# Identity products on TensorE in the pauses at the stage seams of an eight-stage network kernel

## The chip, the cores and the metric

The kernel runs on all 8 cores of one Trainium2 chip. Cores 0 to 3 are one die, cores 4 to 7 the other. Each core works on its own share of the batch and never talks to another core, so all eight run the same program on other data. A time is the device time in microseconds (us) of the slowest core. On each core TensorE (PE) multiplies matrices out of SBUF into eight PSUM banks, VectorE (DVE) and ScalarE (ACT) read these banks and write SBUF, GpSimd (POOL) works in SBUF alone, and SyncE (SP) mostly issues DMAs. A chain in this text is a row of steps of which each waits for the one before it.

## The reference

Twelve residual steps of a small network, on rows of 128 features, 256 rows to a sequence:

```
x = x + 0.5 * _L0_ffn_ref(_layernorm(x, axis=-1), ...)
x = x + _L0_attn_ref(_layernorm(x, axis=-1), ...)
x = x + 0.5 * _L0_ffn_ref(_layernorm(x, axis=-1), ...)
x = x + 0.5 * _L1_ffn_ref(_layernorm(x, axis=-1), ...)
x = x + _L1_attn_ref(_layernorm(x, axis=-1), ...)
x = x + 0.5 * _L1_ffn_ref(_layernorm(x, axis=-1), ...)
x = x + 0.5 * _L2_ffn_ref(_layernorm(x, axis=-1), ...)
x = x + _L2_attn_ref(_layernorm(x, axis=-1), ...)
x = x + 0.5 * _L2_ffn_ref(_layernorm(x, axis=-1), ...)
x = x + 0.5 * _L3_ffn_ref(_layernorm(x, axis=-1), ...)
x = x + _L3_attn_ref(_layernorm(x, axis=-1), ...)
x = x + 0.5 * _L3_ffn_ref(_layernorm(x, axis=-1), ...)
return x
```

L0's ffn is a product with a matrix of signs, scaled, biased and clipped; its attention is softmax attention of 16 heads with relative positions. L1's ffn picks one of 8 experts (a 128x128 matrix each) for every row; its attention looks at windows of 48 rows and mixes heads. L2's ffn sends every row to 2 of 16 gated experts and a shared one; its attention has one head. L3's ffn is one gated network with 384 hidden features; its attention is a quotient of two products, with no softmax. All of it is in float32, a few operands are bfloat16.

## The kernel before

The twelve steps are run as eight stages, one function call each (`STAGES`, L29): `att0` (with L0's first ffn in it), `ffn1` (with L0's second ffn), `att1`, `ffn1`, `ffn2`, `att2`, `att3` (with L2's second ffn and L3's first), `ffn3`. A stage is one block (`att3` has two), in which every engine has its own instruction list, written out by hand; `Signal` objects are semaphores between the lists. At the end of a block each engine drains, and all engines meet at a barrier; L185, which leaves the stage, adds a second meeting in which POOL clears the semaphores. Nothing of the next stage starts on any engine before both are over. In the profile an engine whose idle time ended with the second meeting is released by "PEq L185" or "POOLq L185", and between the two blocks of `att3` by "PEq L2241".

A core holds a few sequences. `each_turn` (L386) calls a stage's `turn(t, nxt)` for each unit t of the data. Every stage also does the front part of the next one (layer norm, transposed input, routing), by helpers that the lists share: `turn_tokens` and `turn_next` transpose normalised rows with the identity as TensorE's other operand (L368, L396), `expert_product` (L783) multiplies one half of the rows with one of L1's experts (4 products into one bank), `shared_pair` (L501, L502) computes L2's shared expert, and L583 transposes L2's routing weights at the start of the stage that uses them. A product of float32 operands stands in the profile as two matmul records (expert_product's 4 products are x8), a transpose as one.

The places that the change touches, in the order of time:

- The end of `att0`: TensorE transposes the last probabilities (L1898), multiplies them with the values (L1912), and then takes turns with ACT and DVE: L1922, L1929 and L1937 each wait for a copy of what the one before wrote. `ffn1` then begins with products (L783) and folded weights (L761).
- The end of `ffn1` (L801) and the first blocks of `att1` (L2904 scores, L2891 windows, L2916 mixing, L2935 weighing), between which the softmax runs over DVE, POOL and ACT; `att1`'s last outputs (L2947).
- The end of the second `ffn1`: the shared pair, and then L2's routing, a long list of small DVE instructions.
- `ffn2`'s start (L583, L1194, L1197, L1198) and end (L1177); `att2`'s first three units (L368, L1449, L1454, L1462, L1478, L1488) and its end, which again has the shared pair and the routing.
- `att3`'s first block: the start (L583, L2408, L2413, L2414), the turn where the last L2 items end and L3 begins (L2389, L2190, L2185, L396), and its end (L2205). SP and ACT load and store the split operands of L2205 through DRAM in it.

## Time and profile before

| | |
|---|---|
| median of 3 runs | 694.8 us (694.4 to 695.3) |
| the profiled execution's own time | 692.74 us |
| span of its slowest core (core 6) | 690.1 us |
| spans of the eight cores | 686.6 to 690.1 us |
| TensorE, matmul records | 591.3 us busy, 86% |
| TensorE, weight loads | 408.6 us, 59% |
| DVE / ACT / POOL | 442.4 / 294.1 / 234.4 us, 64 / 43 / 34% |
| mean granted TensorE clock, core 6 | 0.936 |

The span is from the first to the last instruction of a core. The profiled execution took 2.6 us more than its slowest span and 2.1 us less than the median. The granted clock is what the chip gave TensorE, as a share of its full 2.4 GHz; in this trace it is 1.00 or 0.50 (1.2 GHz) at any moment, and means between them come from stretches with some of each. Matmul records overlap, and the end of one is modelled, so a run of records takes about 0.2 us more than its number times the distance from start to start.

### The profile page before, as it was taken

To read this page: it belongs to the slowest core of one execution; us is meant where nothing else is said; L and a number is where in the kernel's file an instruction comes from. 1 tells how busy PE (TensorE), PEld (TensorE's weight loads), DVE (VectorE), ACT (ScalarE), POOL (GpSimd) and SP (SyncE) were. 2 spreads that over 40 slices of the span, in tenths; PEclk is the share of its full clock that TensorE was granted. 3 is DMA by queue.
4 is the path that set the end of the run, shared out by engine and by line. 5 is a ranking of instruction groups with operands and counts; after the bars stand their busy time and mean duration, and the time that the engine had idled before them with its cause. 6 is when DMAs were issued, how large, how long until landed. Compare 5 with 4: busy or idle time off the path is not lost. (4 is left out here: it accounts for less than half of the span.)

```text
span 689.1 us, 13635 instructions; the slowest of 8 cores (686.6 to 690.1 us)
## 1 busy us (share of the span) xinstructions
PE 591.3 (86%) x5336; PEld 408.6 (59%) x5336; DVE 442.4 (64%) x1040; ACT 294.1 (43%) x614; POOL 234.4 (34%) x206
## 2 busy tenths in 40 slices
PE   3799999979978999989499987699996698989887
PEld 2676767648767877878355555455553353544444
DVE  6686657736564443636867735666754789788965
ACT  1276766604344335320222333133243584756531
POOL 2323752001021111201323421133236488786640
PEclk9899999968999999999889999699998798999999
DMA  6800120010000000000000000000002332234101
GB/s 203 268 3 20 53 70 3 2 46 2 0 3 2 1 2 2 2 2 1 0 1 0 1 0 0 2 1 0 1 1 80 116 101 94 93 92 119 44 1 30
DMA packets 17374, 25.22 MB, mean 37 GB/s; under 512 B 1904, under 2 KB 13040, under 8 KB 17184
## 3 DMA queue, kind: packets, MB, share of 16 engines
q1 hardware_dynamic: 15472, 23.45, 11.2%
q10 hardware_dynamic: 1840, 0.92, 0.5%
q8 instruction: 42, 0.69, 0.4%
q14 instruction: 20, 0.16, 0.1%
HBM read 20.43 MB, written 3.93 MB: 35 GB/s over the span
## 5 line engine op out<-in xcount | busy, mean ns | idle before, releaser
L2529 POOL TENSOR_TENSOR att_w_fix<-att_miss,att_w 128x512 f32<-128x512 f32 x48 | 65.7, 1383 | 29.2 <-DVE att_w L2486 29.2
L1615 DVE TENSOR_REDUCE att_low<-bank 128x4 f32<-128x1024 f32 x32 | 39.1, 1223 | 29.9 <-PE bank L1884 29.7
L1792 ACT ACTIVATE att_prob<-bank,att_low 128x256 f32<-128x256 f32 x128 | 50.2, 476 | 14.3 <-DVE att_low L1615 11.4
L2205 PE MATMUL bank<-att_q_rows,att_k_rows 72*128 72x256 bf16 x256 | 40.4, 290 | 16.1 <-DVE att_miss L2475 9.7
L2807 POOL TENSOR_TENSOR att_moved<-att_masked,att_low 128x392 f32<-128x392 f32 x16 | 13.5, 842 | 101.9 <-DVE att_low L2738 101.9
L2205 PEld LDWEIGHTS bank<-att_q_rows,att_k_rows 72*128 72x128 bf16 x256 | 22.3, 101 | 37.9 <-issue 14.1
L1878 PE MATMUL bank<-att_k,att_q_heads 64*64 64x256 f32 x512 | 40.2, 389 | 1.4 <-DVE att_q_steps L1573 0.7
L2172 ACT ACTIVATE att_inv<-bank 128x512 f32<-128x512 f32 x64 | 34.8, 598 | 14.2 <-PE bank L2205 14.2
L2343 ACT ACTIVATE att_th<-bank 128x512 f32<-128x512 f32 x24 | 14.3, 597 | 60.4 <-PE bank L2414 53.2
L783 PE MATMUL bank<-wt,ffn_xT 128*128 128x128 f32 x256 | 34.8, 296 | 3.5 <-PEq L185 3.5
L2176 ACT ACTIVATE att_inv<-att_inv 128x512 f32<-128x512 f32 x64 | 37.0, 636 | 0.0
L2628 PE MATMUL bank<-att_w,att_v 128*32 128x256 f32 x256 | 36.3, 408 | 0.8 <-ACT att_oT L2569 0.8
L1898 PE MATMUL bank<-const,att_prob 128*128 128x128 f32 x256 | 36.0, 284 | 1.0 <-DVE att_probT L1609 1.0
L783 PEld LDWEIGHTS bank<-wt,ffn_xT 128*128 128x128 f32 x256 | 32.9, 209 | 4.4 <-issue 4.0
L2628 PE MATMUL bank<-att_w_fix,att_v 128*32 128x256 f32 x192 | 34.3, 388 | 0.9 <-POOL att_w_fix L2529 0.9
L2475 DVE SCALAR_TENSOR_TENSOR att_miss<-bank,att_inv 128x512 f32<-128x512 f32 x48 | 31.3, 680 | 5.2 <-ACT att_inv L2176 5.2
L2947 PE MATMUL bank<-fold_vo,att_aT 128*128 128x128 f32 x256 | 32.0, 286 | 2.4 <-ACT att_aT L2841 0.9
L2250 DVE SCALAR_TENSOR_TENSOR att_hid<-att_th,bank 128x512 f32<-128x512 f32 x24 | 16.4, 683 | 26.3 <-ACT att_th L2343 26.3
L2947 PEld LDWEIGHTS bank<-fold_vo,att_aT 128*128 128x128 f32 x256 | 30.7, 201 | 4.3 <-issue 3.0
L2309 POOL TENSOR_TENSOR att_hid<-att_hid,att_share 128x512 f32<-128x512 f32 x16 | 20.4, 1274 | 37.1 <-DVE att_hid L2252 37.0
L1898 PEld LDWEIGHTS bank<-const,att_prob 128*128 128x128 f32 x256 | 28.3, 144 | 6.2 <-issue 2.6
L801 PE MATMUL bank<-strips,fold_qk 128*128 128x256 f32 x128 | 31.6, 396 | 0.3 <-ACT strip_q L807 0.3
(417 smaller groups left out, 1379.4 us busy)
## 6 DMA issues: line engine op xcount, KB each, us to landing
att_q_rows<-parts_dram SPq DMA_DIRECT2D x48, 96.0 KB
att_k_rows<-parts_dram SPq DMA_DIRECT2D x48, 96.0 KB
parts_dram<-att_parts SPq DMA_DIRECT2D x7, 384.0 KB, 2.6
att_q_again<-att_q_dram SPq DMA_DIRECT2D x8, 256.0 KB
wqkv<-in_L_attn_w_qkv_dram SPq DMA_DIRECT2D x1, 1536.0 KB, 10.3
const<-in_const_dram SPq DMA_DIRECT2D x1, 588.0 KB, 4.0
wd<-in_L_ffn_Wd_dram SPq DMA_DIRECT2D x1, 576.0 KB, 7.7
ffn_raw_int<-in_ffn_w_dram SPq DMA_DIRECT2D x1, 576.0 KB, 3.8
```

Source lines behind the costliest of these rows:

```text
L783: last = pe.matmul(bank[:, k * P:(k + 1) * P], g["ffn_xT"][:, t, k * P:(k + 1) * P], g["wt"][:, WE1 + e, :], start=True, stop=True)
L801: last = pe.matmul(dst[:, m * S:(m + 1) * S], g["fold_qk"][:, 2 * w + m, :], g["strips"][:, t % 2, :, KEYS - 16:KEYS], start=True, stop=True)
L1615: dve.tensor_reduce(low[:, u % 2, :], unit_b[u % 2].rearrange("p half two c -> p (half two) c"), AX.X, ALU.max, negate=True).then_inc(low_ ...
L1792: last = act.activation(prob[:, u % 2, two, half, :], unit_b[u % 2][:, half, two, :], ACT.Exp, bias=low[:, u % 2, 2 * half + two:2 * half ...
L1878: pe.matmul(unit_b[u % 2][cols, half, two, :], q_heads[rows, t % 2, 4 * u + 2 * two + m, :, :].rearrange("p h i -> p (h i)"), k[rows, t % ...
L1898: last = pe.transpose(flip_b[two][:, (2 * j + half) * P:(2 * j + half + 1) * P], prob[:, u % 2, two, half, j * P:(j + 1) * P], c("ident"))
L2172: act.activation(inv[:, n % 4, :], den_b[n % DEN][:, :], ACT.Ln).then_inc(logged.sem, 1)
L2176: act.activation(inv[:, n % 4, :], inv[:, n % 4, :], ACT.Exp, scale=-1.0).then_inc(inverted.sem, 1)
L2205: last = pe.matmul(banks[e][:, j * S:(j + 1) * S], k_rows[:, kind, 2 * p + e, j * P:(j + 1) * P], q_rows[:, kind, 2 * p + e, :], start=Tru ...
L2529: pool.tensor_tensor(flat(w_fix[:, place % 4]), miss[:, n % 4, :], flat(w[:, n % 6]), ALU.mult).then_inc(w_pool.sem, 1)
L2628: last = pe.matmul(o_b[32 * grp:32 * grp + 32, 0:S], v[:, t % 2, j, at:at + 32], src, start=(m == 0 and j == 0 and term == 0), stop=(m == ...
L2947: last = pe.matmul(out_ps[:, k * P:(k + 1) * P], aT[:, h, k * P:(k + 1) * P], g["fold_vo"][:, h, :], start=(h == 0), stop=(h == H - 1))
```

## The change

A helper `idle_products(pe, g, dst, n)` writes n products of the identity with itself into the first 128 columns of a bank. It is called at 28 places of TensorE's list with 136 products in all. The bank it writes is not read before real work overwrites it. Two waits come with it: 32 products wait until DVE has kept a fourth expert's output (`y_kept.at(1, 4)`), and in `att3` the wait for `share_ready` stands one swap and two steps earlier. No other engine's list changes.

```diff
+def idle_products(pe, g, dst, n):
+    for _ in range(n):
+        pe.matmul(dst[:, 0:P], g["c"]("ident"), g["c"]("ident"), start=True, stop=True)
...
@@ ffn1, end of the tensor list
                         strip_queries(pe, g, 0, w, fold_b[w % 2]).then_inc(sq_ps.sem, 1)
+                    idle_products(pe, g, misc, 5)
                 if side is not None:
                     pe.wait_ge(y_kept.sem, y_kept.at(1, 3))
                     shared_pair(pe, g, 0)
+                    pe.wait_ge(y_kept.sem, y_kept.at(1, 4))
+                    idle_products(pe, g, g["bank"][6], 32)
@@ ffn2
                 way.turn_weights(pe, 0)
+                idle_products(pe, g, gb[1], 3)
...
                 down(LAST1)
+                idle_products(pe, g, gb[0], 4)
@@ att2
                     if t + 2 < NB:
+                        idle_products(pe, g, free_b, (3, 6)[t])
                         pe.wait_ge(s["xT_ready"].sem, s["xT_ready"].at(t + 1, 1))
...
                         project(t + 2)
+                    idle_products(pe, g, free_b, 2)
                     pe.wait_ge(s["v_ready"].sem, s["v_ready"].at(t, 1))
...
                 turn_tokens(pe, g, ln, turned, s["xT_ps"], 1)
+                idle_products(pe, g, free_b, 3)
                 scores(0)
...
                 shared_pair(pe, g, 0)
+                idle_products(pe, g, probT_b, 10)
@@ att0
+                        if n == NB * UNITS - 2 and two == 0:
+                            idle_products(pe, g, bank[2], 3)
...
                         weigh_values(NB - 1, a, e)
+                idle_products(pe, g, bank[2], 2)
                 to_tokens(NB - 1)
+                idle_products(pe, g, bank[2], 3)
                 to_features(NB - 1)
+                idle_products(pe, g, bank[2], 1)
                 outputs(NB - 1)
+                idle_products(pe, g, bank[2], 5)
@@ att3, first block
                 way.turn_weights(pe, 0)
+                idle_products(pe, g, gate_b[1], 3)
                 for n in range(len(items)):
                     if n == LAST_R1 + 1:
                         down(n - 2)
+                        pe.wait_ge(share_ready.sem, shares[-1])
+                        idle_products(pe, g, share_b[0], 4)
                         swap(pe, 0)
                         down(n - 1)
                         pe.wait_ge(s["swapped"].sem, 1)
                         project(pe, 1)
-                        pe.wait_ge(share_ready.sem, shares[-1])
+                        idle_products(pe, g, share_b[0], 15)
                         turn_next(pe, g, norms[3], share_b[1], plain_ps)
+                        idle_products(pe, g, share_b[0], 2)
...
                 denominators(pe, 0, 1)
+                idle_products(pe, g, share_b[0], 5)
@@ att1
+                        if n == 0:
+                            idle_products(pe, g, q_b[0], 3)
                         if b < B - 1:
                             scores(n + 1)
+                        if n in (1, 2):
+                            idle_products(pe, g, q_b[0], 2 * n)
...
+                        if n == 0:
+                            idle_products(pe, g, q_b[0], 5)
                         if b > 0 or t == 0:
                             mixing(n)
...
                 weigh(BLOCKS - 1)
+                idle_products(pe, g, q_b[0], 2)
                 for k in range(N):
                     outputs(NB - 1, k)
+                idle_products(pe, g, q_b[0], 3)
```

What this does to TensorE's list is shown at two places. The line numbers after the change are 6 to 15 higher; L364 is the helper's product, and its `bank<-const` is the identity on both sides. The first place is the end of `att0`, before:

```order
L1937 MATMUL bank<-wt,att_1_oT 128x128 x2
L471 MATMUL bank<-wt,ffn_xT 128x8 x4
L1898 MATMUL bank<-const,att_1_prob 128x128 x8
L1912 MATMUL bank<-att_1_probT,att_1_v 32x256 x32
L1922 MATMUL bank<-const,att_1_o_rows 128x128 x4
L1929 MATMUL bank<-const,att_1_o_tok 128x128 x2
L1937 MATMUL bank<-wt,att_1_oT 128x128 x2
L1564 UNCONDITIONAL_BRANCH
```

and after:

```order
L1929 MATMUL bank<-att_1_probT,att_1_v 32x256 x32
L364 MATMUL bank<-const 128x128 x2
L1939 MATMUL bank<-const,att_1_o_rows 128x128 x4
L364 MATMUL bank<-const 128x128 x3
L1946 MATMUL bank<-const,att_1_o_tok 128x128 x2
L364 MATMUL bank<-const 128x128
L1954 MATMUL bank<-wt,att_1_oT 128x128 x2
L364 MATMUL bank<-const 128x128 x5
L1579 UNCONDITIONAL_BRANCH
```

Two, three and one products stand ahead of the three steps that wait for a copy, and five ahead of the stage's end (the branch); three more stand within the last but one L1898. The second place is the start of `att2`, before:

```order
L368 MATMUL bank<-const,xn 128x128 x2
L1462 MATMUL bank<-att_7_qk 128x256 x2
L1449 MATMUL bank<-att_7_xT,wt 128x256 x2
L1454 MATMUL bank<-wt,att_7_xT 128x128 x2
L1462 MATMUL bank<-att_7_qk 128x256 x2
L368 MATMUL bank<-const,xn 128x128 x2
L1478 MATMUL bank<-const,att_7_prob 128x128 x4
L1449 MATMUL bank<-att_7_xT,wt 128x256 x2
L1454 MATMUL bank<-wt,att_7_xT 128x128 x2
L1488 MATMUL bank<-att_7_v,att_7_probT 128x128 x4
```

and after:

```order
L364 MATMUL bank<-const 128x128 x3
L1473 MATMUL bank<-att_7_qk 128x256 x2
L1460 MATMUL bank<-att_7_xT,wt 128x256 x2
L1465 MATMUL bank<-wt,att_7_xT 128x128 x2
L1473 MATMUL bank<-att_7_qk 128x256 x2
L364 MATMUL bank<-const 128x128 x3
L374 MATMUL bank<-const,xn 128x128 x2
L1490 MATMUL bank<-const,att_7_prob 128x128 x4
L1460 MATMUL bank<-att_7_xT,wt 128x256 x2
L1465 MATMUL bank<-wt,att_7_xT 128x128 x2
L364 MATMUL bank<-const 128x128 x2
L1501 MATMUL bank<-att_7_v,att_7_probT 128x128 x4
```

Three products stand ahead of the first scores (L1462 before), three ahead of the wait for the third unit's rows (L368 before), and two ahead of the weighing (L1488 before), with no pause of TensorE at the first and the last of these places.

## Rows read from the trace of the kernel before

**Rows 1.** Cores: span and mean granted clock.

```profile
core 2: 686.6 us, clock 0.943
...
core 6: 690.1 us, clock 0.936
```

**Rows 2.** Core 6, stretches: length; busy PE, PEld, DVE, ACT, POOL; clock; DMA.

```profile
138.10:144.90 6.80, 5.97 (x49) 3.67 (x52) 1.73 (x7) 0.59 (x1) 0.00 (x0) 0.50 0.00 0
151.70:158.50 6.80, 6.05 (x34) 5.41 (x34) 2.31 (x11) 1.09 (x2) 3.23 (x3) 0.50 0.39 119
...
196.10:199.50 3.40, 3.36 (x74) 2.77 (x74) 1.81 (x5) 1.00 (x2) 0.84 (x1) 0.50 0.03 5
...
339.40:349.70 10.30, 5.25 (x9) 1.99 (x9) 6.47 (x25) 0.60 (x1) 1.69 (x2) 0.50 0.00 0
...
435.00:441.80 6.80, 6.08 (x20) 4.31 (x20) 4.08 (x19) 0.74 (x2) 0.00 (x0) 0.50 0.00 0
445.30:452.10 6.80, 6.02 (x10) 1.93 (x9) 4.29 (x15) 1.15 (x3) 2.69 (x2) 0.50 0.00 1
527.20:534.00 6.80, 6.03 (x9) 2.67 (x9) 1.12 (x2) 1.70 (x3) 4.63 (x4) 0.50 0.47 145
```

**Rows 3.** The same view, stretches ahead of such falls of the clock.

```profile
134.60:138.10 3.50, 2.11 (x17) 1.87 (x18) 1.84 (x4) 2.32 (x6) 0.00 (x0) 0.99 0.02 5
147.00:151.70 4.70, 1.80 (x10) 1.14 (x10) 1.21 (x3) 0.45 (x2) 0.00 (x0) 1.00 0.00 0
```

**Rows 4.** Timeline, TensorE: start, length, line, names, shape, records; then [idle before, releaser].

```profile
152.45 2.05 PE L783 MATMUL bank<-wt,ffn_xT 128*128 128x128 f32 x8 [2.08 <-PEq L185]
...
165.80 1.16 PE L783 MATMUL bank<-wt,ffn_xT 128*128 128x128 f32 x8
...
321.73 9.18 PE L783 MATMUL bank<-wt,ffn_xT 128*128 128x128 f32 x80
```

**Rows 5.** Timeline, the end of the first attention, and two runs of an earlier turn.

```profile
121.54 1.09 PE L1898 MATMUL bank<-const,att_prob 128*128 128x128 f32 x8
122.57 1.07 PE L1912 MATMUL bank<-att_probT,att_v 128*32 128x256 f32 x16
...
138.01 1.91 PE L1898 MATMUL bank<-const,att_prob 128*128 128x128 f32 x8
...
140.75 5.67 PE L1912 MATMUL bank<-att_probT,att_v 128*32 128x256 f32 x64 [0.83 <-issue]
...
150.41 0.42 DVE L1603 TENSOR_TENSOR x_all<-bank,x_all 128x256 f32<-128x256 f32 x1 [1.70 <-PE bank L1937]
```

**Rows 6.** Timeline, outputs of the second attention, and the start of the two-expert stage.

```profile
305.15 9.01 PE L2947 MATMUL bank<-fold_vo,att_aT 128*128 128x128 f32 x64 [0.92 <-ACT att_aT L2841]
...
342.53 0.22 DVE L577 TENSOR_TENSOR parts<-ffn_open_left,ffn_open_rounded 128x64 f32<-128x64 f32 x1
...
343.67 1.09 PE L583 MATMUL bank<-const,parts 128*128 128x128 f32 x4 [8.78 <-PEq L185]
...
346.07 2.08 PE L1197 MATMUL bank<-ffn_xT,wg 128*128 128x512 f32 x2
...
350.08 1.12 PE L1197 MATMUL bank<-ffn_xT,wg 128*128 128x512 f32 x2
```

**Rows 7.** Timeline, the third attention: its first scores, third unit and end.

```profile
411.34 1.13 PE L1462 MATMUL bank<-att_qk 128*128 128x256 f32 x4
...
424.66 2.00 PE L1449 MATMUL bank<-att_xT,wt 128*128 128x256 f32 x4
...
441.10 1.40 PE L502 MATMUL bank<-ffn_xT,sgu 128*128 128x512 f32 x2
...
443.32 0.23 DVE L577 TENSOR_TENSOR parts<-att_open_left,att_open_rounded 128x64 f32<-128x64 f32 x1
```

**Rows 8.** Timeline, the last DMA issues of the fourth attention's first block, and TensorE behind it.

```profile
542.28 0.65 SPq L2238 DMA_DIRECT2D att_k_rows<-parts_dram  x1
...
543.71 0.60 PE L2205 MATMUL bank<-att_q_rows,att_k_rows 72*128 72x256 bf16 x4 [2.27 <-PEq L2241]
```

2 lines of the change are left out of this document (1 added, 1 removed).

## The prediction

> **What bounds the kernel now.** I read the cores first: core 6 is the slowest, and a core with a little more clock ends 3.5 us earlier [rows 1]. The chain of waits on the page covers only a few per cent of the span, so I asked for TensorE's clock instead, in stretches. Core 6 runs at half clock (0.50, 1.2 GHz) in 13 stretches from the first attention's end to the last stage; seven of them are shown, 3.4 to 10.3 us each [rows 2]. In most of them TensorE is busy nearly throughout, which means that there the others wait for a slow TensorE. Each stands behind a place where TensorE had pauses: ahead of the fall at 151.7 us it was busy 1.80 of 4.70 us [rows 3], and ahead of the one at 339.4 it had been idle since 343.67 - 8.78 = 334.9 [rows 6]. These pauses are the seams: TensorE waits for a copy of its own last result, or for the meeting of all engines. Whatever the products do, they do it by these falls. So the questions are which of the 13 go away, which of these were on the path, and what the products delay.
>
> **The price of a product.** One is two records. In a long run at full clock 72 more records take 9.18 - 1.16 = 8.02 us, 0.111 us each, so a product costs 0.22 us. At half clock eight records take 2.05 us instead of 1.16, 0.11 us more each, so it costs 0.44 us [rows 4].
>
> **What goes faster, if a stretch returns to full clock.** Each term is a run of records at half clock against a run of the same kind at full clock.
> 1. End of the first attention. L1898 x8: 1.91 - 1.09 = 0.8. L1912 at full clock: 16 records in 1.07, of which 0.2 is the tail, so 64 take 3.7, against 5.67: 2.0. Behind it ACT, DVE and TensorE only pass one result on. Sum 2.8 [rows 5].
> 2. Start of the expert stage: two L783 x8 and the L761 x16 between them, each 0.9 longer (2.05 - 1.16) [rows 4]. TensorE is busy 6.05 of 6.80 us there [rows 2]: 2.7.
> 3. Outputs of the second attention: 64 records at 0.111 plus the tail are 7.4, against 9.01: 1.6 [rows 6].
> 4. Start of the two-expert stage. L583: four transposes at half distance, 0.4. L1197: 2.08 - 1.12 = 1.0, its twin L1198 0.9, L1194 some 0.2. One is in part covered by DVE's norm: 2.4 [rows 6].
> 5. Third attention's third unit: L1449 2.00 against 1.13 for L1462, which has the same number and width of records, 0.9; L1454 and L1488 behind it 0.8: 1.7 [rows 7].
> 6. Start of the stage after it (445.3): as 4, though L583 is at full clock already, and part of a second pair is at half: 2.4 [rows 2].
>
> Together 13.6 us. The rest I take at nothing. At 196.1 the softmax of the second attention goes around DVE, POOL and ACT, and TensorE's 3.36 us could at most give back half, 1.7. At 435.0 the products stand ahead of and behind the pauses that matter, so the fall should stay (0 to 0.8). At 527.2 up to 3.2 us of TensorE's time come back, but the block ends with SP, which is still issuing loads at 542.28 while TensorE has been idle for 2.27 us when it is released [rows 8]: a TensorE that is done earlier waits longer there, and then meets the next block at half clock as before. Nothing was put at 172.2, 581.8 and 622.8.
>
> **What the products cost.** Between a result and its copy they lie in a pause that is longer than they are. The 32 take 7.0 us from 334.9, to 341.9, and DVE ends at 342.75 [rows 6]: DVE, not TensorE, sets that meeting, as long as the clock doesn't fall among them. Where they are not covered:
> - Ends of stages. The meeting waits for the last engine. At the first attention's end TensorE ended at 152.45 - 2.08 = 150.37, DVE at 150.83 [rows 4, 5]; with five products TensorE ends at 151.5, 0.65 late. At the third attention's end ten products after 442.50 end at 444.7, DVE at 443.55: 1.15 [rows 7]. The three ends between, with 5, 3 and 4 products, come to 0.5, 0.2 and 0.15 by the same working. Sum 2.65.
> - Start of the third attention. L1462 at 411.34 has no idle time ahead of it [rows 7], so three products cost 0.66 less 0.2 that the tail hides, 0.45; two ahead of L1488, in each of two units, 0.45 each. This is the row's chain, projection to scores to softmax to next rows. Sum 1.35.
>
> The moved wait for `share_ready` costs nothing: ACT's last such copy is done several us before. The new wait for a fourth kept output neither: DVE has kept it before the shared pair ends.
>
> **The sum.** 13.6 - 4.0 = 9.6 us. Two things move it, one each way. At 134.6 TensorE is busy 2.11 of 3.50 us [rows 3], and only three products go in, just ahead of or at the start of this stretch, so on some cores the first fall may stay; as the slowest core counts, I take off half of 2.8. And when everything comes some us earlier, falls without products land elsewhere: the one at 172.2 is 3.4 us of solid TensorE, worth 1.7, and may vanish; others may appear. I add 1.1 for it. That leaves 9.3 us: span 690.1 to 680.8, the execution's own 692.74 to 683.4, and from the median 694.8 to **685.5**.
>
> **Rivals.**
> - *The products don't hold the clock up.* They do nothing useful, multiply zeros and ones, and are the same work as a transpose with the identity. Then all 13 falls stay, and only costs remain: 2.65 at the ends; 1.8 at the third attention (the last pair at half clock, 0.9); the 32 meet the fall at 339.4, 20 done by then and 12 left at 0.44, so they end at 344.7, 1.9 after DVE; three after L583 twice at half clock in a pause of 0.8, 0.4 each. Sum 7.2: 702.0 us. For it: the falls come also where real transposes were part of the work, as at 134.6. Against it: they are issued as plain products. Chance 0.06. The Trainium skill ("TensorE: Matmul & The Clock Gate", Part 4: PE-mode transpose) says that a transpose doesn't count as busy for the clock as a matmul does; by that rule this rival's mechanism would need products with the identity to be treated as transposes, and its time is the one above. No row here separates the two.
> - *A fall comes in spite of the 32.* They are the largest group, and must end by 342.75 to be free. If the clock falls while they run, in one of the cores, the rest costs 0.44 each and the meeting slips by up to 1.9 us, the ten at 442.5 by up to 3.3, and terms 4 and 6 (4.8) are lost. With term 1 lost too, 9.6 - 2.8 - 4.8 - 1.9 - 2.2 is -2.1: 696.9 us, slower. It decides from the point where half of each group runs at half clock. Against: ahead of both groups TensorE has been busy at full clock. Chance 0.04.
> - *The falls move.* Term 1 stays lost in the slowest core, and two unfilled pauses that now just escape are hit, at 1.7 each: 9.6 - 2.8 - 3.4 is 3.4, 691.4 us; with both expert-stage starts (2 and 6) only half gained, 694 us. What speaks for it is how alike the cores are in [rows 1] and how much one fall is worth. Chance 0.14, of which 0.05 within 0.2%.
>
> **How the numbers follow.** The forecast has 0.76. Its own range: all of 13.6, the fall at 172.2 and part of the one at 435.0 on top, less 2.6 of costs, gives 14.3 (680.5); half of the terms lost in the slowest core gives 5 or so (690). To reach 8 in 10 I extend it to a part of the third rival: 680.5 to 691.5. A difference of 0.2% (1.4 us) is about what a measurement of this kernel can tell from none. Faster by more: 0.76 and 0.09 of the third rival, 0.85. Within: 0.05. Slower: 0.06 + 0.04 = 0.10.
>
> **What would show it.** In the cores' view the slowest clock rises from 0.936 to some 0.96. In stretches, full clock at the places of 151.7, 305.3, 339.4, 424.8 and 445.3; still half behind 527, 544 and 581.8. L1912 x64 in 3.7 us and L2947 x64 in 7.4 show terms 1 and 3. In the timeline the last product at a stage's end stands later than the last instruction of DVE or ACT. A span of the part from 520 to 690 that is shorter by over 2 us would show that I was wrong to give nothing there. Unchanged clocks would make the first rival right.

## The result, and the profile after the change

The kernel before took 694.4 us (median of the 5 runs of this comparison, 691.0 to 695.3). The changed kernel took 682.5 and 684.2 us in the quickest two of its five executions; their mean is 0.985 of the mean before, with a 95% interval of 0.982 to 0.988: some 10 us less. The forecast was 685.5 us, 0.987 of the median that it started from (694.8). The profiled execution took 682.52 us. In part of the executions, of every kernel here, two or more cores ran a long stretch, mostly the last attention, at a granted clock of 0.81 and took 5 us or more longer (the median of all five is 688.7); what follows is read from executions, cores and stages that were spared this.

The cores' view answers to [rows 1]: span and mean granted clock (the other three cores: 676.4 to 677.7 us).

```profile
core 0: 680.7 us, clock 0.968
core 1: 674.8 us, clock 0.980
core 2: 679.8 us, clock 0.968
core 3: 675.6 us, clock 0.978
core 4: 679.6 us, clock 0.973
```

The cores were alike before (686.6 to 690.1). Now they differ by 6 us, and the slowest core is one of two (0 and 2) that kept one particular fall of the clock. Core 4, which did not, ends only 1.1 us sooner. The stretches of core 0, as in [rows 2], first those that are at full clock now:

```profile
153.50:160.30 6.80, 6.64 (x68) 6.12 (x69) 4.87 (x18) 2.17 (x4) 3.23 (x3) 1.00 0.35 119
187.50:194.30 6.80, 6.30 (x188) 5.63 (x192) 4.41 (x8) 1.71 (x3) 1.15 (x2) 1.00 0.02 5
304.00:307.40 3.40, 3.40 (x33) 3.40 (x32) 0.00 (x0) 0.00 (x0) 0.00 (x0) 1.00 0.00 0
339.70:350.00 10.30, 9.62 (x37) 5.16 (x38) 8.19 (x21) 3.33 (x6) 3.26 (x3) 1.00 0.00 0
437.70:444.50 6.80, 6.63 (x29) 3.79 (x29) 5.80 (x17) 2.44 (x5) 4.12 (x3) 1.00 0.01 2
527.00:531.40 4.40, 4.06 (x31) 3.21 (x30) 1.99 (x3) 3.09 (x5) 2.19 (x2) 1.00 0.43 132
```

and those that are not:

```profile
138.90:145.70 6.80, 5.97 (x55) 3.44 (x56) 1.73 (x7) 0.59 (x1) 0.00 (x0) 0.50 0.00 0
429.00:432.40 3.40, 3.40 (x17) 3.27 (x16) 1.96 (x9) 0.74 (x2) 0.00 (x0) 0.50 0.02 5
534.80:545.00 10.20, 6.79 (x29) 2.77 (x28) 10.10 (x21) 4.90 (x11) 7.15 (x6) 0.50 0.34 107
572.30:579.20 6.90, 6.32 (x25) 3.11 (x24) 5.69 (x8) 2.64 (x5) 5.43 (x5) 0.51 0.20 58
613.30:616.70 3.40, 3.32 (x14) 1.53 (x15) 3.40 (x6) 1.96 (x4) 2.83 (x3) 0.50 0.47 123
```

Of the 13 stretches at half clock five are left ahead of the last stage's end. Seven of the eight that went lay behind pauses that were filled; the one at 172 did not, and went all the same.

To see where the time went I use the length of each stage, from one release of all engines to the next. The timeline shows such a seam where TensorE's idle time ended with the meeting; core 0 of the changed kernel (the meeting itself is over some 0.15 us before TensorE's first record):

```profile
153.56 1.13 PE L789 MATMUL bank<-wt,ffn_xT 128*128 128x128 f32 x8 [1.58 <-PEq L185]
187.57 0.90 PE L2930 MATMUL bank<-strips,strip_q 128*32 128x49 f32 x64 [0.93 <-PEq L185]
...
534.51 0.76 PE L2226 MATMUL bank<-att_q_rows,att_k_rows 72*128 72x256 bf16 x4 [3.45 <-PEq L2262]
659.41 1.10 PE L1313 MATMUL bank<-ffn_xT,wt 128*128 128x512 f32 x2 [1.73 <-PEq L185]
```

So the expert stage takes 187.57 - 153.56 = 34.0 us. All stages, in us:

| stage | before, core 6 | after, core 0 | after, all cores | forecast change | change, core 6 to core 0 |
|---|---|---|---|---|---|
| first attention | 152.3 | 153.4 | 148.4 to 153.4 | -0.75 | +1.1 |
| expert stage | 37.7 | 34.0 | 34.0 or 35.6 | -3.3 | -3.7 |
| second attention | 125.45 | 124.1 | 124.0 to 124.1 | -1.4 | -1.3 |
| expert stage again | 28.1 | 28.1 | 28.1 to 28.2 | 0 | 0 |
| two-expert stage | 65.0 | 62.7 | 62.7 | -2.25 | -2.3 |
| third attention | 36.1 | 35.25 | 35.2 to 35.4, or 36.9 | +0.8 | -0.9 |
| last attention, first block | 98.9 | 96.75 | 96.3 to 97.6 | -2.4 | -2.2 |
| last attention, second block | 125.1 | 124.9 | 122.1 to 125.1 | 0 | -0.2 |
| last stage | 21.4 | 21.4 | 21.4 | 0 | 0 |

The forecast column groups the prediction's own terms; with its two corrections (half of term 1, and 1.1 for the fall at 172) it adds to -9.3, and the spans differ by 690.1 - 680.7 = 9.4. Two lines don't fit, the first and the third attention, and they offset each other. The table sets two different cores side by side, since the time is that of the slowest; from core 0 to core 0 the change is 688.2 - 680.7 = 7.5 us, and the mean of the eight cores fell by 10.6 (688.37 to 677.73).

The timeline lines that answer to [rows 5 and 6], again of core 0:

```profile
138.49 1.62 PE L1913 MATMUL bank<-const,att_prob 128*128 128x128 f32 x8
...
140.94 5.97 PE L1929 MATMUL bank<-att_probT,att_v 128*32 128x256 f32 x64 [0.83 <-issue]
...
150.70 1.28 PE L364 MATMUL bank<-const 128*128 128x128 f32 x10
150.90 0.42 DVE L1618 TENSOR_TENSOR x_all<-bank,x_all 128x256 f32<-128x256 f32 x1 [1.70 <-PE bank L1954]
...
302.71 7.38 PE L2973 MATMUL bank<-fold_vo,att_aT 128*128 128x128 f32 x64 [0.28 <-ACT att_aT L2867]
...
338.69 0.23 DVE L583 TENSOR_TENSOR parts<-ffn_open_left,ffn_open_rounded 128x64 f32<-128x64 f32 x1
...
339.83 0.63 PE L589 MATMUL bank<-const,parts 128*128 128x128 f32 x4 [1.67 <-PEq L185]
...
341.55 1.12 PE L1206 MATMUL bank<-ffn_xT,wg 128*128 128x512 f32 x2
```

The second attention's 64 output records take 7.38 us instead of 9.01. The routing weights' transposes take 0.63 instead of 1.09, and L1206 1.12 instead of 2.08, with DVE's L583 still the last step ahead of that meeting, so the 32 products in front of it were hidden. But L1929, the values of the first attention (L1912 before), still takes 5.97 us in core 0. In core 1 the same 64 records take 3.66:

```profile
137.16 1.07 PE L1913 MATMUL bank<-const,att_prob 128*128 128x128 f32 x8
...
139.06 3.66 PE L1929 MATMUL bank<-att_probT,att_v 128*32 128x256 f32 x64 [0.83 <-ACT att_probT L1796]
...
149.36 1.13 PE L789 MATMUL bank<-wt,ffn_xT 128*128 128x128 f32 x8 [1.58 <-PEq L185]
```

From the start of L1913 to the first record of the next stage it is 12.20 us in core 1 and 15.07 in core 0 (14.44 in core 6 before): the fall costs 2.87, and the products 0.63 where it stays.

### The profile page after: what moved, and what is told of

Its sections match the earlier page's. It is cut to its first block and busy times, and to the rows that moved or that the text cites. A ratio compares the mean times of both kernels' runs of the same rounds, so it can differ in the third digit from the quotient of the medians.

```text
span 680.7 us, 14178 instructions; the slowest of 8 cores (674.8 to 680.7 us)
## 1 busy us (share of the span) xinstructions
PE 604.7 (89%) x5608; PEld 428.7 (63%) x5608; DVE 442.4 (65%) x1040; ACT 294.2 (43%) x614; POOL 234.6 (34%) x206
## 5 line engine op out<-in xcount | busy, mean ns | idle before, releaser
L1913 PE MATMUL bank<-const,att_prob 128*128 128x128 f32 x256 | 35.7, 282 | 0.3 <-DVE att_probT L1624 0.3
L364 PE MATMUL bank<-const 128*128 128x128 f32 x272 | 35.8, 279 | 0.0
L364 PEld LDWEIGHTS bank<-const 128*128 128x128 f32 x272 | 33.5, 194 | 2.1 <-issue 1.7
L789 PE MATMUL bank<-wt,ffn_xT 128*128 128x128 f32 x256 | 31.5, 278 | 2.5 <-PEq L185 2.5
L2330 POOL TENSOR_TENSOR att_hid<-att_hid,att_share 128x512 f32<-128x512 f32 x16 | 20.4, 1276 | 35.0 <-DVE att_hid L2273 34.9
L2973 PE MATMUL bank<-fold_vo,att_aT 128*128 128x128 f32 x256 | 30.3, 277 | 2.2 <-issue 1.3
L2512 DVE SCALAR_TENSOR_TENSOR att_w<-bank,att_inv 128x512 f32<-128x512 f32 x48 | 31.3, 678 | 0.9 <-PE bank L2226 0.9
L789 PEld LDWEIGHTS bank<-wt,ffn_xT 128*128 128x128 f32 x256 | 29.6, 192 | 3.4 <-issue 2.8
```

The lines of the kernel that those rows point to most:

```text
L364: pe.matmul(dst[:, 0:P], g["c"]("ident"), g["c"]("ident"), start=True, stop=True)
L789: last = pe.matmul(bank[:, k * P:(k + 1) * P], g["ffn_xT"][:, t, k * P:(k + 1) * P], g["wt"][:, WE1 + e, :], start=True, stop=True)
L1913: last = pe.transpose(flip_b[two][:, (2 * j + half) * P:(2 * j + half + 1) * P], prob[:, u % 2, two, half, j * P:(j + 1) * P], c("ident"))
```

## The experiments

In every diff the names are those of the change. "Core n" is a core of the profiled execution.

**1. Transposes in place of products.**

```diff
-    for _ in range(n):
-        pe.matmul(dst[:, 0:P], g["c"]("ident"), g["c"]("ident"), start=True, stop=True)
+    for _ in range(2 * n):
+        pe.transpose(dst[:, 0:P], g["c"]("ident"), g["c"]("ident"))
```

> The edit: every product of the identity with itself becomes two transposes of the identity (a transpose is one record, a product two), at the same places. Theory: what holds the clock is that TensorE has work, of whatever kind, so the transposes hold it as the products did: the execution within 1.5 us of the changed kernel's 682.5, the expert stage 34.0 or 35.6 us long, the two-expert stage 62.7, the third attention 35.2 to 36.9, granted clock of the cores 0.965 to 0.98. Rival: transposes don't hold the clock, and the products did only because they are issued as products. Then the half-clock stretches of the kernel before come back at the expert stage's start (length 37 to 38), at the two-expert stage's start (65 or more) and in the third attention (37 or more), and with the cost of the added work on top the execution takes 697 to 702 us. The Trainium skill (TensorE: Matmul & The Clock Gate, Part 4: PE-mode transpose) says that a transpose doesn't count as busy for the clock as a matmul does; by that rule the rival's time comes out.

Its executions took 692.1 to 713.1 us, each with cores at 0.81, so the expected time was not tested and the stages have to decide. In the profiled one all eight cores are spared up to 522 us: the first attention is 148.6 to 152.8 us, the expert stage 34.0 or 35.5, the second attention 124.0 to 124.1, the two-expert stage 62.65, the third attention 35.1 to 36.8. These are the changed kernel's lengths, to within 0.1 us where a stage has one length only. Cores 4 and 5, which were spared until the last stage, end at 677.8 and 677.6. Stretches of core 4 behind three seams:

```profile
152.50:159.30 6.80, 6.70 (x68) 6.15 (x69) 4.91 (x18) 2.17 (x4) 3.23 (x3) 1.00 0.36 119
...
338.60:345.40 6.80, 6.62 (x29) 3.73 (x29) 5.79 (x17) 2.44 (x5) 1.90 (x2) 1.00 0.00 0
436.50:443.30 6.80, 6.65 (x29) 3.72 (x29) 5.83 (x17) 2.47 (x5) 4.14 (x3) 1.00 0.01 2
```

Full clock in each, so transposes with the identity hold the clock as products do, and the prediction's first rival is gone in both of its forms: the products hold the clock, and even if the chip took them for transposes, they would hold it. The Trainium skill ("TensorE: Matmul & The Clock Gate", Part 4: PE-mode transpose) says that a transpose doesn't count as busy for the clock in the same way; the stretches above don't agree, and the measurement decides here.

**2. The products of the first attention alone.** All other calls of the helper go; the two waits of the change stay.

```diff
-                    idle_products(pe, g, misc, 5)
...
-                    idle_products(pe, g, g["bank"][6], 32)
...
-                idle_products(pe, g, free_b, 3)
...
-                idle_products(pe, g, share_b[0], 5)
```

> The edit: the products of the first attention stay, all the others go. Lengths of the stages in the changed kernel are 34.0 to 35.6 (expert stage), 124.0 (second attention), 28.15, 62.7 (two-expert stage), 35.3 to 36.9 (third attention), 96.3 to 97.6 and 122 to 125 (last attention's two blocks), and in the kernel before 37.5, 125.4, 28.1, 65.0, 36.1, 98.3 to 99.0, 122 to 125. Theory: each group of products works on its own stage. Then the expert stage keeps 34.0 to 35.6, since its start lies behind the five products at the first attention's end, and every later stage is as long as in the kernel before, within 0.4 us: second attention 125.4, two-expert stage 65.0, third attention 36.1, last attention's first block 98.3 to 99.0. The execution is then some 688 to 690 us. Rival: the gains of the later stages come from everything having moved by some us, and not from the products there. Then two or more of them stay shorter by over 1 us, and the execution is 686 us or less.

690.59 us, one execution. The expert stage is 33.5 us in six cores and 35.1 in two: its gain does come from the products of the first attention, and 33.52 against 34.01 is what the five at its own end cost, 0.49. The two-expert stage is back at 64.9 to 65.0 in all cores and the last attention's first block at 98.0 to 99.0, as the theory had it. The second attention is back at 125.4 to 125.7 in four cores, but 124.6 to 124.8 in two, and 123.9 and 124.1 in two more, whose fall came at 185 us, where TensorE was not in the way. Only in three of these four is it the fall that term 3 is about (the 64 output records take 9.0 us in cores 0, 2 and 6, and 7.38 in the other five); in core 3 it is one at 197.6, 13.6 us into the stage. The third attention is 33.6 us in two cores and 35.5 to 37.4 in the rest. So the two-expert stage and the last attention follow their own group in every core. In the second and third attention a core can be lucky without one: what a fall costs depends on where in the stage it lies. The two lucky cores (1 and 3) show the third attention with no products and 3.4 us of half clock; here core 1:

```profile
400.09 0.41 PE L374 MATMUL bank<-const,xn 128*128 128x128 f32 x2 [1.62 <-PEq L185]
...
433.69 0.66 PE L589 MATMUL bank<-const,parts 128*128 128x128 f32 x4 [2.64 <-PEq L185]
```

**3. The third attention without its ten products at the end.**

```diff
                 shared_pair(pe, g, 0)
-                idle_products(pe, g, probT_b, 10)
```

> The edit: the ten products at the third attention's end go. The prediction priced them at 1.15 us of that stage. Theory A (the prediction's working): the stage shrinks by about 1 us, from 35.25 (six cores) and 36.9 (two cores) to 34.1 and 35.8, and the start of the stage behind it falls to half clock again, so that this one grows from 96.3 to 97.6 by 2.4, to 98.3 to 99.5. Theory B: in the changed kernel TensorE's last record of the stage ends at 436.52 and VectorE's meeting instruction at 436.58, so the ten cost nothing: the stage keeps its 35.25 or 36.9, and the one behind it grows by 2.4 all the same. A second rival: they hold nothing either, because the shared pair ahead of them is enough; then no stage changes.

682.64 us, one execution. Cores 0 and 5 have the same 3.4 us at half clock as in the changed kernel, and the stage takes 35.25 and 34.94 us there, against 35.25 and 35.29 with the ten: they cost 0 to 0.35. In the two cores with 6.8 us at half clock it takes 36.2, against 36.9 with them: 0.7. The 1.15 of the forecast is nowhere. In seven cores the block behind grows to 97.9 to 99.4 us; one (core 5) had no fall there and stays at 96.5. So they hold the next stage's start in seven cores of eight, and theory B is right. The timeline of the changed kernel shows why they are free, where [rows 7] had TensorE's pair end at 442.50 and VectorE at 443.55:

```profile
433.27 1.02 PE L508 MATMUL bank<-ffn_xT,sgu 128*128 128x512 f32 x2
...
434.13 2.39 PE L364 MATMUL bank<-const 128*128 128x128 f32 x20
...
436.31 0.22 DVE L583 TENSOR_TENSOR parts<-att_open_left,att_open_rounded 128x64 f32<-128x64 f32 x1
```

The clock is back at 432.4, before the pair. The pair ends at 434.29, 2.24 us before VectorE's last step and not 1.05, and ten products fit into that: they end at 436.52, VectorE at 436.53.

**4. The third attention without its other products.**

```diff
-                        idle_products(pe, g, free_b, (3, 6)[t])
...
-                    idle_products(pe, g, free_b, 2)
...
-                idle_products(pe, g, free_b, 3)
```

> The edit: in the third attention the three products ahead of the first scores, the three and six ahead of the next tokens' transposes, and the two in each unit ahead of the outputs go; the ten at the end stay. The prediction took 1.35 us as their cost and 1.7 us as their gain (the stretch at 424.8), and left the fall at 435.0 where it was. What came is one stretch of 3.4 us (six cores) or 6.8 us (two cores) instead of 10.2. Theory A: the products held the clock through both: without them the stage has 10.2 us of half clock again and is 36.1 us long, as in the kernel before, though the ten at its end are still there. Theory B: the second fall got shorter because everything comes some us earlier, not by the products; then the stage has 3.4 to 6.8 us of half clock without them too and loses only their cost: 33.9 to 35.5 us long.

681.96 us in one of two executions (711.0 in the other). Two stretches of core 0, 10.2 us at half clock:

```profile
407.00:410.40 3.40, 3.37 (x12) 2.99 (x13) 0.15 (x1) 1.99 (x7) 0.00 (x0) 0.51 0.00 0
424.10:430.90 6.80, 6.08 (x22) 4.95 (x23) 3.25 (x15) 0.74 (x2) 0.00 (x0) 0.50 0.00 0
```

Six cores look so and take 36.9 to 37.3 us. That is theory A in the clock: the products there hold it through both stretches, also the one at 435.0, which I had left where it was. The length is over its 36.1, since at 10.2 us of half clock the ten products at the end do cost (36.9 against 36.1 in the kernel before, where the stretches lie elsewhere in the stage). One core (2) has 6.8 us in one stretch and takes 35.6. One (3) happened to fall for 3.4 us only and takes 34.40, against 35.25 for as much half clock with the products: 0.85 is their price on top of the ten. Alone they cost what I had forecast: 34.94 in core 5 of experiment 3 against 33.60 in core 1 of experiment 2 is 1.34, and the ten alone cost 34.40 - 33.60 = 0.8. (Each of the four cases has 3.4 us of half clock, 27 us or so into the stage; the cases with one group alone rest on one or two cores each.) The whole execution is no slower than the changed kernel's 682.5, so one execution and its slowest core do not show what this stage lost.

**5. Without the 32.**

```diff
-                    pe.wait_ge(y_kept.sem, y_kept.at(1, 4))
-                    idle_products(pe, g, g["bank"][6], 32)
```

> The edit: the 32 products behind the shared pair, and the wait ahead of them, go. Everything else of the change stays, the three products after the weights' transposes in the next stage too. Theory: the 32 cost nothing where they stand (the stage's end is VectorE's) and they alone keep the next stage's start at full clock: the stage with the kept outputs stays at 28.1 to 28.2 us, and the two-expert stage behind it grows from 62.7 to 65.0 us, its length in the kernel before, with half clock (0.50, 1.2 GHz) for 6.8 to 10.3 us from about 333; the stages behind it are as in the changed kernel. Rival: the pause alone is not what lowers the clock, since TensorE was busy before it and the three products and the stage's own work come soon behind it: the two-expert stage then stays within 0.5 us of 62.7.

The expert stage before the seam takes 28.10 to 28.12 us in all cores (28.13 to 28.17 with the 32), so they are free, as the forecast had it. The two-expert stage takes 64.3 in three cores and 65.4 to 65.5 in three more; two (4 and 5) ran it at 0.81. Core 3, the stretch across the seam:

```profile
330.00:340.20 10.20, 3.95 (x13) 2.80 (x14) 7.58 (x25) 0.60 (x1) 2.51 (x2) 0.50 0.01 2
```

The theory holds: all eight cores have a stretch of 10.2 us there. The three products behind the seam don't help where the clock has fallen ahead of it. The executions took 712.8 to 718.8 us, all with cores at 0.81.

**6. Without the products at the very end of four stages.**

```diff
@@ att0
-                idle_products(pe, g, bank[2], 5)
@@ ffn1
-                    idle_products(pe, g, misc, 5)
@@ att1
-                idle_products(pe, g, q_b[0], 3)
@@ ffn2
-                idle_products(pe, g, gb[0], 4)
```

> The edit: the products at the very end of four stages go: five at the first attention's, five at the expert stage's, three at the second attention's, four at the two-expert stage's. The others stay. The prediction priced the four at 0.65, 0.5, 0.2 and 0.15 us. The run without any product behind the first attention has shown the expert stage 0.49 us shorter (33.52 against 34.01). Theory A: the prices hold and the products earn more than that at the next stage's start: the first attention is 0.65 shorter, the expert stage grows by 2.2 or more (2.7 for the fall at its start, less 0.5), second attention and two-expert stage are shorter by 0.1 to 0.2 each if no fall comes, and the third attention's start may fall. Execution 683 to 686 us. Theory B: the products inside the stages are enough, and those at the ends only cost: four stages are shorter by 1.5 us together, and none is longer: 680.5 to 681.5 us.

The two executions took 714.9 and 718.2 us. I read cores 2, 3, 6 and 7 of the first, which were spared up to 523 us. The expert stage grew to 36.4 (core 2) and 37.7 us (the others), with the fall at its start back, here in core 7:

```profile
148.90:155.70 6.80, 5.97 (x32) 5.35 (x32) 2.31 (x11) 1.08 (x2) 3.22 (x3) 0.50 0.37 119
```

The second attention takes 123.8 us instead of 124.0 to 124.1 and the two-expert stage 62.5 instead of 62.7, and no fall came behind either in these four cores. So the five at the first attention's end earn their place (0.65 for more than 2.2), and the others' prices are 0.25 and 0.15, as forecast (0.2 and 0.15). Theory A is right for the first and theory B for the second attention's end. For the two-expert stage's end theory A holds in one core of eight: core 4, at 1.00 again from 188 us on, has

```profile
419.90:423.30 3.40, 2.94 (x10) 2.25 (x9) 0.00 (x0) 0.86 (x2) 0.00 (x0) 0.50 0.00 0
```

at the third attention's start, which takes 36.95 us there, against 35.2 to 35.4 in the other seven. In the traces of the changed kernel no core falls at this place, so the four products there do hold something, at times.

**7. More products.** Besides those shown, the first attention has four products for three at the place of the change and three behind its last transposes of probabilities, and the third attention has three more ahead of a second step of the next stage's.

```diff
@@ att0
+                        if n == NB * UNITS - 2 and two == 1:
+                            idle_products(pe, g, bank[2], 2)
@@ ffn1, ahead of the gates
+                                pe.wait_ge(folded.sem, 2 * 4)
+                                idle_products(pe, g, fold_b[0], 3)
@@ att2, ahead of turn_next
+                        idle_products(pe, g, free_b, 3)
@@ att3, end of the first block
-                idle_products(pe, g, share_b[0], 5)
+                idle_products(pe, g, share_b[0], 16)
@@ att3, second block
+                        if t == 0 and p < 2:
+                            idle_products(pe, g, turned[:, 3 * P:4 * P], (3, 10)[p])
...
+                        if t >= 1 and p == 0:
+                            pe.wait_ge(s["v_ready"].sem, s["v_ready"].at(t, 1))
+                            idle_products(pe, g, turned[:, 3 * P:4 * P], (5, 3, 3)[t - 1])
```

> The edit adds products at the pauses where TensorE still falls to half clock in the changed kernel: one more, two and three in the first attention's last transposes (gaps of 0.30, 0.61 and 0.83 us at 135.6, 136.5 and 140.1 in core 0), three between the next tokens' transposes and the gates (gap 0.68 at 168.9), three and three at the third attention's end (0.74 at 425.4, 0.68 at 427.3), eleven more at the end of the last attention's first block (TensorE idle 3.0 us), three and ten at its second block's start (0.75 and 2.5), and five, three and three behind the values of each later turn (2.7, 1.6, 1.5). Theory: any of these falls goes when its pause is filled, and is worth about 0.4 us for each us at half clock where TensorE sets the pace. First attention 148.5 to 150 us in all cores (two of them had 152.7 and 153.4), expert stage 34.0 in all (four had 35.55), third attention 33.8 to 34.5 (was 35.25 to 36.9), last attention's second block 118 to 120 (was 122.2 to 125.1); slowest core near 672, execution 673 to 676 us. Rival: the last attention is bound by VectorE and the loads, so that a full clock there gives nothing, and its second block stays at 121.5 us or more: 678 to 680 us. Second rival: the falls move to pauses not filled, and stages that lose one gain less than 1 us: 680 us or more.

The five executions took 699.1 to 758.8 us. In the profiled one core 6 was spared to its end, the others in most stages; core 6 ends at 679.1, where the theory had 672. First attention: 149.0 to 150.3 us in six spared cores, none with the fall that core 0 of the changed kernel kept. Expert stage: 34.0 in the same six. Third attention: 34.9 in the six that were spared there, with no fall inside. So far the theory. But then the first block of the last attention takes 98.4 to 100.5 us in these instead of 96.3 to 97.6. Core 6, the seam and the stretch behind it:

```profile
428.99 2.39 PE L364 MATMUL bank<-const 128*128 128x128 f32 x20
...
433.49 0.63 PE L589 MATMUL bank<-const,parts 128*128 128x128 f32 x4 [2.10 <-PEq L185]
```

```profile
434.30:437.70 3.40, 3.40 (x9) 1.71 (x8) 3.26 (x13) 0.00 (x0) 1.38 (x1) 0.50 0.01 2
```

Since the unit ahead of it got faster, the ten products end 0.9 us before VectorE does, TensorE is idle for 2.10 us instead of 1.23, and the clock falls behind the seam. A fill that was exact became too short when its neighbour was mended. And the second block takes 125.7 us in core 6, more than the 122.1 and 122.4 that two cores of the changed kernel reach:

```profile
568.22 2.50 PE L364 MATMUL bank<-const 128*128 128x128 f32 x10 [4.32 <-DVE att_v L2158]
570.51 1.91 PE L2233 MATMUL bank<-att_q_rows,att_k_rows 72*128 72x256 bf16 x8
```

The first turn ran at full clock to 540, TensorE was done with it 3 us sooner, and then waited 4.32 us instead of 2.71 for VectorE. That gives nothing, as the rival said. Worse, the five products stand behind that wait, at half clock by then, ahead of the denominators that the others wait for. The second rival, that falls move, is right too.

**8. A version with what worked.** Experiment 7 without its last addition, without the products at the ends that cost 0.5, 0.25 and 0.15, with 13 products at the third attention's end, and with 6, 19 and 15 for 4, 15 and 5 in the last attention's first block.

```diff
-                idle_products(pe, g, probT_b, 10)
+                idle_products(pe, g, probT_b, 13)
...
-                idle_products(pe, g, gb[0], 4)
```

> The edit keeps of the wider version what the cores with an undisturbed clock spoke for, and drops the rest. Kept: the additional products in the first attention's last transposes, ahead of the expert stage's gates, at the third attention's end, and three and ten at the start of the last attention's second block. Dropped: the five, three and three behind a wait for the values in that block's later turns (TensorE was released 1 to 2 us late there), and the products at the ends of the expert stage, the second attention and the two-expert stage, which cost 0.5, 0.25 and 0.15 us and held nothing that a run without them lost. Changed: ten to thirteen at the third attention's end, because the stage end has become VectorE's and TensorE fell to half clock 0.9 us into the next stage (434.3); 4 to 6, 15 to 19 and 5 to 15 in the last attention's first block. Theory: first attention 149 to 150.3 us, expert stage 33.5, second attention 123.8, two-expert stage 62.5, third attention 34.9, last attention's first block 96.0 to 96.6 (it was 98.7 to 100.5 in the wider version), second block 119 to 121; slowest core 670 to 673, execution 672 to 675 us, 0.971 of the kernel before. Rival A: dropping the products at the ends lets a fall in behind one of them (second attention or two-expert stage 1.5 to 2.4 longer): 675 to 678. Rival B: the second block isn't TensorE's, and a full clock in its first turn is taken back at the second one's start: it stays at 122 to 125, execution 675 to 678 us.

The quickest of its five executions took 681.04 us, against 693.5, 694.0 and 694.6 for the kernel before: well above the theory's 672 to 675 and rival B's 675 to 678. In the profiled one the first attention is 149.0 to 150.6, the expert stage 33.5, the two-expert stage 62.5 in all cores, as expected. The third attention is 34.9 in six, but 36.6 in two cores, which fell at 399 and 402 us: the four products at the two-expert stage's end did hold something, as in core 4 of experiment 6. One core fell at 293 (127.8 for its second attention instead of 123.8). And the second block of the last attention is 122.0 and 122.1 in two spared cores, 124.6 to 126.7 in the other four: rival B.

**9. The changed kernel again**, unedited, beside experiment 8.

> The changed kernel itself, unedited, on the same chip as the version with more products, so that the two can be set beside each other and beside the kernel before. Theory: 0.985 of the kernel before, as in the first comparison (0.982 to 0.988), 682 to 685 us; first attention at 148 to 150 us in most cores and 152 to 153.5 in one to three of them. Rival: the first comparison was lucky in where the falls lay, and with the falls in other cores the ratio is 0.99 or more.

Its six executions took 693.0 to 749.0 us, each with cores at 0.81, and the kernel before beside them 693.5 to 725.1, so whether the 0.985 comes again is left open here. The stages of the profiled one ahead of 523 us are those of the first comparison: first attention 148.6 to 150.0 in four cores and 152.4 to 153.6 in the other four, expert stage 34.0 or 35.5, second attention 124.0 to 124.1, two-expert stage 62.7, third attention 35.2 to 35.5, or 36.9 in two.

**10. Half-row products in the last attention.** Against experiment 8: 15 at the third attention's end, the four at the two-expert stage's end again, three ahead of each of the second attention's last two weighings, the last attention's second block without the three and ten at its start, and in it

```diff
+                        if t >= 1 and p == 0:
+                            for _ in range((11, 6, 6)[t - 1]):
+                                pe.matmul(o_b[0:64, 3 * P:4 * P], g["c"]("ident")[:, 0:64], g["c"]("ident"), start=True, stop=True)
```

> The edit, against the version before it: the third attention's end gets 15 products (13 still left one core falling 2 us into the next stage), the two-expert stage's end gets its four back (without them two of eight cores fell at its end, at 399.4 and 402.3, 1.7 us each), the second attention gets three ahead of its last two weighings (two pauses of 0.67 us; one core fell there, at 293.1, 3.9 us), and the last attention's second block starts as in the changed kernel. New there: eleven, six and six products with 64 output rows at the start of its second, third and fourth turn (pauses of 2.7, 1.6 and 1.5 us), in the half of the output bank whose sums are complete, so that they wait for nothing. Theory: the falls behind those pauses (at 570, 610 and 630 in some cores) are what makes this block 122.1 us in some cores and 124.9 to 126.7 in others, and products of half the rows hold the clock too: the block takes 120.5 to 122.1 us in all cores, the third attention 34.9, the first block 96.2 to 97.5, the second attention 123.8; slowest core 673 to 675, execution 675 to 677 us, 0.974 of the kernel before. Rival A: products that fill half the output rows don't hold the clock as full ones do: the falls stay and the block is at 122 to 126.7 us as before, execution 679 to 681 us. Rival B: they hold it, but TensorE was not on the path there, and the block is 122 in all cores at best.

682.02 us in the quickest execution and 688.4 to 689.7 in the other six, which had cores at 0.81; with four of these counted the ratio is 0.994 (0.992 to 0.996). Up to the second block it is what was aimed at: no core falls between 26 and 527 us, and the eight are alike (148.5 to 150.4, 33.5, 123.9, 28.2, 62.7, 35.1, 96.3 to 97.6). In the second block the fall at 570 is gone in seven of eight cores, so half-row products hold the clock too, which speaks against rival A. (The first stretch at half clock is 13.7 us here in seven cores, where most had 10.2; core 6 of the changed kernel has 13.7 as well, and falls again at 572.) But four cores take 127.8 to 128.2 us, with 10.2 us at half clock, as here in core 1:

```profile
608.70:618.90 10.20, 9.79 (x40) 4.03 (x40) 7.04 (x12) 4.41 (x9) 5.17 (x4) 0.50 0.41 120
```

One with 6.8 us takes 126.1. Three cores without a fall there take 122.2 to 123.0, so at its best the block is as long as in the kernel before (122.1), as rival B had it. Core 4 shows what I had misplaced:

```profile
561.28 2.62 PE L2685 MATMUL bank<-const 128*64 128x128 f32 x22
563.83 1.05 PE L2232 MATMUL bank<-att_q_rows,att_k_rows 72*128 72x256 bf16 x8
```

```profile
593.57 1.52 PE L2685 MATMUL bank<-const 128*64 128x128 f32 x12
...
605.87 0.61 PE L2232 MATMUL bank<-att_q_rows,att_k_rows 72*128 72x256 bf16 x4 [1.64 <-DVE att_miss L2507]
```

The eleven fill a pause, the six at 593.57 delay a TensorE that had none, and the pause of 1.64 us comes 11 us later.

**11. The last placement mended.** The six and six of experiment 10 go, the eleven stay, and in place of the others:

```diff
+                        if t == 2 and p == 3:
+                            pe.wait_ge(s["added"].sem, s["added"].at(1, 1))
+                            idle_products(pe, g, turned[:, 3 * P:4 * P], 5)
+                        if t == 3 and p == 2:
+                            idle_products(pe, g, turned[:, 3 * P:4 * P], 6)
```

> The edit, against the version before it, is in the last attention's second block alone. There the eleven half-row products at the second turn's start took the fall at 570 away in seven of eight cores, but the six and six at the third and fourth turn's start stood where TensorE had no pause (they cost 1.3 us each), and the real pauses of 1.64 and 1.54 us came 11 us later (604.2 and 628.6 in core 4). So those two groups go, and five products go ahead of the third turn's sixth denominators, behind a wait for the output's addition, and six ahead of the fourth turn's fifth. Theory: the falls at 607 to 619 us (10.2 us of half clock in four cores, which made the block 127.8 to 128.2 us long against 122.2 to 123.0 where there was none) go, and with 2.6 us of misplaced products gone the block takes 119.5 to 121.5 us in all cores; up to its start all cores are alike, at 528.5 to 530.5. Slowest core 672 to 673.5, an undisturbed execution 674 to 676 us. Rival A: the five behind the wait come too late, the fall at 607 stays and some cores keep 124 to 127 us: 678 to 681 us. Rival B: the block is bound elsewhere and stays at 122.1 in the best core, as it did in the kernel before: 675.5 to 677 us.

All executions had cores at 0.81; the quickest, 689.6 and 689.8 us, give 0.993 (0.992 to 0.995) of the kernel before. In the profiled one six cores were spared up to the last stage; the first and the last of them to end:

```profile
core 5: 676.4 us, clock 0.974
...
core 7: 673.0 us, clock 0.981
```

673.0 to 676.4 us, against 674.8 to 680.7 in the changed kernel's first profile. The gap of 1.64 us is filled and the long fall at 607 is gone, but a short one comes at 600 in four of them, and the block takes 122.3 to 124.7, in between rival B's 122.1 and rival A's 124 to 127, and never the 119.5 to 121.5 of the theory. In core 0 the whole stretch behind the first attention is at full clock:

```profile
152.00:527.00 375.00, 347.07 (x3069) 264.04 (x3068) 223.74 (x584) 130.69 (x268) 93.55 (x85) 1.00 0.02 7
```

and in core 6 of the kernel before, for comparison:

```profile
152.00:527.00 375.00, 324.48 (x2769) 239.43 (x2769) 219.88 (x585) 124.91 (x258) 87.84 (x82) 0.94 0.02 4
```

**12. The changed kernel beside it.**

> The changed kernel, unedited, beside the version with all falls filled, on one chip. Theory: 0.985 of the kernel before (0.982 to 0.988), slowest core 679.5 to 681.5, and 1.0 to 1.3 per cent over the filled version where both are undisturbed. Rival: the two are within 0.5 per cent, since what is filled more in the last attention's second block isn't on the path.

The six executions took 690.6 to 731.9 us, all with cores at 0.81, and nine of the eleven of the kernel before beside them 693.2 to 695.3. So little of what the spared cores gain reached a whole execution here, and why long stretches at 0.81 came in six of six executions with the products and in two of eleven without them, no run explains. Four cores of the profiled execution were spared up to the last stage, and the slowest of them reaches that stage at 657.8 us, against 654.5 for the slowest of the six in experiment 11: 0.5%, the rival's figure rather than the theory's. One of the four (core 7) has half clock from 294.5 to 304.7 us, a place where the kernel before has none, and takes 128.05 us for the second attention instead of 124.1.

## Why the prediction was right, and where it was not

*What bounds the kernel* (half-clock stretches behind pauses at the seams): shown at three seams. Where a group is taken out, the fall is back behind it: at the two-expert stage's start in all eight cores (experiments 2 and 5), behind the third attention in seven of eight (3), behind the first attention in the four read (6). At the second attention's outputs it is less clean: without its products the fall is back in three cores of eight, and others fell elsewhere (2).

*Term 1, the first attention's end (2.8, of which I counted half):* wrong in the slowest core. The size was right where the fall went: L1929 x64 takes 3.66 us in core 1, forecast 3.7, and the whole is 15.07 - 12.20 = 2.87, forecast 2.8. But cores 0 and 2 kept it (core 0 takes 153.4 us for this stage, 153.6 before), and as they are the slowest, nothing of it counts. Of the +1.1 in the table 0.63 are the products; the other 0.5 is there before the first of them runs, since core 0 is that much later than core 6 was. My correction by half was a mean, and the time is that of the slowest core; the reason I gave for it (three products only, ahead of that stretch) was the right one, and six more there (experiment 7) took the fall away in every core that was spared.

*Terms 2, 3, 4 and 6* hold. Expert stage: 37.7 to 35.55 where the fall at 167 stayed, with 0.5 of end products on top, 2.6 against 2.7. Second attention: 9.01 to 7.38 is 1.6, as forecast. Two-expert stage: 2.3 net, forecast 2.25; start of the block behind the third attention 2.2, forecast 2.4. The fall at 172 vanished in four cores for 1.55 (I had given it 1.7 and counted 1.1).

*Term 5 and the third attention's costs* were the other miss. I forecast the stage 0.8 longer (1.7 less 1.35 less 1.15), and it is 0.9 shorter. Gain and price both failed by one sentence, that the fall at 435.0 "should stay". The products ahead of it shorten it (experiment 4 shows 10.2 us again without them). The gain is then 36.13 - 33.60 = 2.5 instead of 1.7 (experiment 2's two lucky cores): the 0 to 0.8 that I left out came in full. And the last pair runs at full clock, VectorE sets the end, and the ten cost 0 to 0.35 instead of 1.15 (experiment 3). The price of the products ahead of the scores and the outputs, 1.35, was right where they stand alone (1.34); both groups together cost 35.25 - 33.60 = 1.65 instead of 2.5, as each hides in part behind the other. I had priced them in the state of the kernel before and added them up; they had to be priced together, in the state that they bring about. In the two cores with 6.8 us at half clock the stage is 0.8 longer than before, just as the forecast said.

*What I put at nothing.* The ends with SP (527) and the second block (544, 581.8, 622.8): its length is 124.9 against 125.1, right. That 527 itself would still be at half clock was wrong: the stretch 527 to 531.4 is at 1.00. The block is 2.2 us shorter, no more than term 6 forecast without it. The fall at 196 is gone too, and nothing was right for it: the outputs of the second attention start 115.0 us into their stage before and 115.1 after. In the second block experiment 7 shows the same from the other side: three us gained there in the first turn are waited away at the second.

*The costs at the ends.* First attention: TensorE ends at 151.98, VectorE at 151.32, 0.66 against 0.65. Expert stage 0.49 against 0.5, second attention 0.25 against 0.2, two-expert stage 0.15 against 0.15.

*The sum* came out at 9.4 against 9.3 because two misses of 1.7 to 1.9 us, one each way, cancel: the first attention and the third. That is luck; without it the forecast would have been off by nearly 2 us, still within its range. The third rival's picture, falls that stay in the slowest core or move, was right as a mechanism and too dear in its price; a fall at a new place came in the second attention of experiment 12. The first is refuted (experiment 1), the second didn't occur in the first comparison.

## What to carry to other kernels

Fill a pause with idle work only as far as another engine hides it, and price the fill in the clock state that it creates; mending one pause shortens the neighbouring fill, so every one must be looked at again afterwards. Look at every core: a fall that goes in six of eight cores is worth nothing if the slowest keeps it. And a restored clock only pays where TensorE sets the pace: in the last attention's second block full clock in the first turn was waited away at the next. Judge it by whole executions too: what the cores gained here was visible stage by stage, but in the two later comparisons (experiments 9 and 12) little of it was left in the time of the slowest core.

## What the runs showed of the hardware

- Transposes with the identity held the granted clock at 1.00 as products did (experiment 1), and so did products with 64 output rows at the place of a 2.7 us pause (experiment 10, seven of eight cores). I had expected to lose by one of them.
- The same stretch of half clock has very different prices. In the third attention 3.4 us cost 0.35 (35.25, against 34.9 in three cores of experiment 5 that had the same products and no fall), and 6.8 us cost 2.0 (36.9). In the second attention 10.2 us at 293 cost 3.9 (127.8 against 123.8 to 123.9, experiment 8). And 3.4 us cost 1.4 there when they start 13.6 us into the stage, but nothing when they start 6 us in: the outputs start 116.6 us into the stage in the first case (core 3 of experiment 2), 115.0 in the second (core 6 before), and 115.1 in core 0 of the changed kernel, which has no fall ahead of them.
- Cores with the same instructions fall at different places. In the changed kernel two cores fell at 138 us, four at 166 to 170, two at neither, and none at both; in experiment 9 it was four, two and two. I had expected one pattern for all, as the kernel before nearly has it.
